# A last stage sorted into three segments, and half of a batch loaded on another queue

## What was changed

The last group gets a third segment. For each expert `half_row` is the row that is free after the first 256 tokens of the last batch: `count` sums them in one more column for that batch (four more matmuls), and `place` adds one operation on DVE. `rest_sizes` has 13 operations instead of 8, `SEG` is 24, and the arrays of `tile_rows` in the last group are 24x24. POOL fills larger constants at the start. Rows of the first three batches and of the half lie in the first 35 tiles, that is in pairs 0 to 17 (`HALF_PAIRS` is 18). The number of tiles stays 39.

The load of the first half of the last batch moves from ACT's list to SP's, behind the three `load_results` and ahead of the stores; it waits for pairs 0 to 17. ACT keeps the load of the second half, behind all pairs.

For pair 18 (`BY_TILES`, the last but one), the second tile's contraction goes to bank 5, and DVE moves the two tiles with one copy each, the first as soon as its own four matmuls are done. POOL waits for each tile by itself.

```diff
--- before.py
+++ after.py
@@ -65,7 +65,9 @@
     SPARE_ROW = E * CAP
     ROWS = SPARE_ROW + NSPARE * P
     NOWHERE = 1 << 20
-    SEG = 2 * E
+    SEG = 3 * E
+    HALF = T // 2
+    NT_HALF = ((EARLY + 1) * 2 * T + 2 * HALF + MOST) // P
 
     def group_of_pair(q):
         return max(g for g in range(G) if q >= PFIRST[g])
@@ -93,8 +95,10 @@
     HALVED = 0x5F3759DF
     STEPS = 3
     TABLES_AT = 1
+    BY_TILES = PAIRS - 2
     TANH_AT = PFIRST[2] + 2
     EARLY_PAIRS = pair_of(NT_EARLY - 1) + 1
+    HALF_PAIRS = pair_of(NT_HALF - 1) + 1
 
     ctx = ExitStack()
     with ctx, nc.allow_low_precision(reason="sums of whole numbers below 2**24, kept as integers"):
@@ -174,9 +178,13 @@
 
         srt = sb("srt", [P, N, E])
         sel = sb("sel", [P, N, E], u32)
-        pick = sb("pick", [P, B, 2, J + 1, E], bf16)
+        pick = sb("pick", [P, B, 2, J + 2, E], bf16)
         row0 = sb("row0", [P, B + 1, E])
         row0_127 = sb("row0_127", [P, E])
+        half_row = sb("half_row", [P, E])
+        half_up = sb("half_up", [P, E], i32)
+        til_half = sb("til_half", [P, E], i32)
+        low_half = sb("low_half", [P, E])
         slot_e = sb("slot_e", [P, B, J, E])
         slot_p = sb("slot_p", [P, B, 2, J, E])
         slots = sb("slots", [P, B, 2 * J], u32)
@@ -249,13 +257,17 @@
 
             return bank[1 + e % 2]
 
+        def o_of(q, i):
+
+            return bank[5][:, 0:D] if q == BY_TILES and i == 1 else o_ps[:, i * D:(i + 1) * D]
+
         def tab_of(g):
 
             return (yT_ps if g == 0 else eT_ps)[0:1, 0:2 * NT[g]]
 
         def pos_of(b):
 
-            return sc_of(b)[:, 0:(J + 1) * E].rearrange("p (j e) -> p j e", e=E)
+            return sc_of(b)[:, 0:(J + 2) * E].rearrange("p (j e) -> p j e", e=E)
 
         s_fpack, s_wq, s_lpack, s_bv = sem("s_fpack"), sem("s_wq"), sem("s_lpack"), sem("s_bv")
         s_rows = [sem(f"s_rows{b}") for b in range(B)]
@@ -288,6 +300,7 @@
         s_srt, s_sel, s_pick, s_pos, s_slote, s_row0, s_slotp, s_slots = (
             sem("s_srt"), sem("s_sel"), sem("s_pick"), sem("s_pos"), sem("s_slote"), sem("s_row0"), sem("s_slotp"),
             sem("s_slots"))
+        s_half_row = sem("s_half_row")
         s_full, s_rest, s_fillr, s_rowtab, s_tab_ps, s_tab = (
             sem("s_full"), sem("s_rest"), sem("s_fillr"), sem("s_rowtab"), sem("s_tab_ps"), sem("s_tab"))
         s_scat = [sem(f"s_scat{b}") for b in range(B)]
@@ -301,6 +314,7 @@
         s_back = [sem(f"s_back{i}") for i in range(NOB)]
         s_ga = [sem(f"s_ga{b}") for b in range(B - 1)]
         s_half_ga = [sem(f"s_half_ga{h}") for h in range(2)]
+        s_o_first, s_ob_first = sem("s_o_first"), sem("s_ob_first")
         s_part, s_part2, s_res, s_out = sem("s_part"), sem("s_part2"), sem("s_res"), sem("s_out")
 
         def loaded(q):
@@ -331,6 +345,13 @@
             n = 2 * J * P
             eng.dma_start(ga[:, b, :, :], y_tok[b * n:(b + 1) * n, :].rearrange("(p i) d -> p i d", p=P)
                           ).then_inc(s_ga[b], 16)
+
+        def load_half(eng, h, q_end):
+
+            for i in range(NOB):
+                eng.wait_ge(s_back[i], back(q_end, i))
+            rows = y_tok[(B - 1) * 2 * J * P:, :].rearrange("(p i) d -> p i d", p=P)
+            eng.dma_start(ga[:, B - 1, h * J:(h + 1) * J, :], rows[:, h * J:(h + 1) * J, :]).then_inc(s_half_ga[h], 16)
 
         @block.sync
         def _(sp):
@@ -406,6 +427,7 @@
                     fill_pads(sp, 0, SP_FILLS)
             for b in range(B - 1):
                 load_results(sp, b, EARLY_PAIRS)
+            load_half(sp, 0, HALF_PAIRS)
             for b in range(B - 1):
                 store_out(b)
             for h in range(2):
@@ -481,8 +503,11 @@
                         bounds_check=ROWS - 1).then_inc(s_scat[b], 16)
 
             def send_back(q):
-                pool.wait_ge(s_ob, q + 1)
                 for i in range(len(tiles_of(q))):
+                    if q == BY_TILES and i == 0:
+                        pool.wait_ge(s_ob_first, 1)
+                    else:
+                        pool.wait_ge(s_ob, q + 1)
                     nc.gpsimd.indirect_dma_start(
                         out=y_tok, out_offset=bass.IndirectOffsetOnAxis(ap=xt[:, q % NX, i, D:W].bitcast(u32), axis=0),
                         in_=ob[:, q % NOB, i, :], in_offset=None,
@@ -584,12 +609,6 @@
             def router_tanh():
                 act.wait_ge(s_distr, 1)
                 nc.scalar.activation(tanh_h[:], dist_r[:], ACT.Tanh, scale=0.5).then_inc(s_tanh, 1)
-
-            def load_half(h):
-
-                rows = y_tok[(B - 1) * 2 * J * P:, :].rearrange("(p i) d -> p i d", p=P)
-                act.dma_start(ga[:, B - 1, h * J:(h + 1) * J, :], rows[:, h * J:(h + 1) * J, :]
-                              ).then_inc(s_half_ga[h], 16)
 
             def scale_half(h):
                 act.wait_ge(s_half_ga[h], 16)
@@ -692,10 +711,7 @@
                     router_tanh()
             for b in range(1, B - 1):
                 scale_second(b)
-            for i in range(NOB):
-                act.wait_ge(s_back[i], back(PAIRS, i))
-            for h in range(2):
-                load_half(h)
+            load_half(act, 1, PAIRS)
             for h in range(2):
                 scale_half(h)
 
@@ -851,6 +867,10 @@
                 nc.vector.tensor_tensor(row0[:, b + 1, :], pos_of(b)[:, J, :], row0[:, b, :], ALU.add
                                         ).then_inc(s_row0, 1)
                 yield
+                if b == B - 1:
+                    nc.vector.tensor_tensor(half_row[:], pos_of(b)[:, J + 1, :], row0[:, b, :], ALU.add
+                                            ).then_inc(s_half_row, 1)
+                    yield
                 dve.wait_ge(s_slote, b + 1)
                 nc.vector.tensor_tensor(slot_p[:, b, :, :, :], pick[:, b, :, 0:J, :],
                                         slot_e[:, b, :, :].unsqueeze(1).to_broadcast([P, 2, J, E]),
@@ -963,21 +983,29 @@
 
 
                 dve.wait_ge(s_row0, B)
+                dve.wait_ge(s_half_row, 1)
                 nc.vector.tensor_tensor(all_up[:], row0[:, B, :], row0_127[:], ALU.subtract).then_inc(s_rest, 1)
+                nc.vector.tensor_tensor(half_up[:], half_row[:], row0_127[:], ALU.subtract).then_inc(s_rest, 1)
                 nc.vector.tensor_scalar(til[:], cnt_up[:], 7, None, ALU.logical_shift_right).then_inc(s_rest, 1)
-                dve.wait_ge(s_rest, 2)
+                dve.wait_ge(s_rest, 3)
                 nc.vector.tensor_scalar(til_all[:], all_up[:], 7, None, ALU.logical_shift_right).then_inc(s_rest, 1)
+                nc.vector.tensor_scalar(til_half[:], half_up[:], 7, None, ALU.logical_shift_right).then_inc(s_rest, 1)
                 nc.vector.tensor_tensor(low[:], til[:], taken[:, G - 2, :], ALU.max).then_inc(s_rest, 1)
-                dve.wait_ge(s_rest, 4)
+                dve.wait_ge(s_rest, 6)
+                nc.vector.tensor_tensor(low_half[:], til_half[:], low[:], ALU.max).then_inc(s_rest, 1)
                 nc.vector.tensor_tensor(n_seg[:, 0:E], low[:], taken[:, G - 2, :], ALU.subtract).then_inc(s_rest, 1)
-                nc.vector.tensor_tensor(n_seg[:, E:SEG], til_all[:], low[:], ALU.subtract).then_inc(s_rest, 1)
                 nc.vector.scalar_tensor_tensor(out=r_seg[:, 0:E], in0=taken[:, G - 2, :], scalar=float(P),
                                                in1=row0[:, 0, :], op0=ALU.mult, op1=ALU.add).then_inc(s_rest, 1)
-                nc.vector.scalar_tensor_tensor(out=r_seg[:, E:SEG], in0=low[:], scalar=float(P), in1=row0[:, 0, :],
+                nc.vector.scalar_tensor_tensor(out=r_seg[:, E:2 * E], in0=low[:], scalar=float(P), in1=row0[:, 0, :],
                                                op0=ALU.mult, op1=ALU.add).then_inc(s_rest, 1)
+                dve.wait_ge(s_rest, 7)
+                nc.vector.tensor_tensor(n_seg[:, E:2 * E], low_half[:], low[:], ALU.subtract).then_inc(s_rest, 1)
+                nc.vector.tensor_tensor(n_seg[:, 2 * E:SEG], til_all[:], low_half[:], ALU.subtract).then_inc(s_rest, 1)
+                nc.vector.scalar_tensor_tensor(out=r_seg[:, 2 * E:SEG], in0=low_half[:], scalar=float(P),
+                                               in1=row0[:, 0, :], op0=ALU.mult, op1=ALU.add).then_inc(s_rest, 1)
 
             def rest_rows():
-                dve.wait_ge(s_rest, 8)
+                dve.wait_ge(s_rest, 13)
                 in_turn(tile_rows(G - 1, n_seg[:], r_seg[:], SEG))
 
             def split_w1(e):
@@ -1063,6 +1091,13 @@
                     dve.wait_ge(s_yT_ps, pair_of(k - NY) + 1)
                 nc.vector.tensor_tensor(y[:, k % NY, :], h_ps[k % 2][:, F:2 * F], sg[:, k % NSG, :],
                                         ALU.mult).then_inc(s_y, 1)
+
+            def move_o_by_tiles(q):
+                dve.wait_ge(s_o_first, 1)
+                dve.wait_ge(s_back[q % NOB], back(q, q % NOB))
```

(15 more changed lines are left out.)

## The program it belongs to

```python
x = x + xattn(layernorm(x), ctx, ctx, Wq, bq, Wk, bk, Wv, bv)     # (4, 512, 128), 77 keys
t = layernorm(x).reshape(-1, 128)
probs = softmax(t @ router_w.T)
topk_w, sel = top_k(probs, 2)                                     # 2 of 8 experts
combine = (one_hot(sel, 8) * topk_w[..., None]).sum(axis=1)
h = einsum('td,eid->tei', t, w1)
y = h[..., 256:] * silu(h[..., :256])
x = x + einsum('tei,ehi,te->th', y, w2, combine)
```

## Where the time went without the edit

| What | Value |
| --- | --- |
| median of 3 runs | 134.6 us (134.55 to 137.45) |
| profiled execution | 134.71 us |
| its span | 132.8 us, mean granted TensorE clock 0.894 |
| PE, DVE, ACT, POOL busy | 76%, 62%, 53%, 60% of the span |

### Its profile

The page is one execution under the profiler, slowest core; times in us unless marked ns, Lnnn a source line. Parts: engine busy times, 40 slices in busy tenths (PEclk is TensorE's granted clock), DMA queues, the critical chain, the costliest instruction groups (busy, mean ns, idle before and its releaser), DMA issues. The chain is left out here.

```text
span 132.8 us, 2848 instructions
## 1 busy us (share of the span) xinstructions
PE 101.3 (76%) x561; PEld 78.8 (59%) x561; DVE 81.8 (62%) x359; ACT 70.3 (53%) x196; POOL 79.7 (60%) x105
## 2 busy tenths in 40 slices
PE   1598997798489273989899999999999999860000
PEld 1496985755245221768688888888778888650000
DVE  5649687589890694277645555575955555529732
ACT  5236279884974954374445444454444555517030
POOL 7333735874778578767877777665555556667000
PEclk9999999999955955599999999999999999998555
DMA  2889992111111144544553434333311110592462
GB/s 67 234 251 374 423 422 109 42 65 40 42 42 60 40 99 120 116 118 101 143 143 98 114 99 122 98 100 103 91 49 44 40 38 27 160 311 87 158 198 79
DMA packets 14568, 16.82 MB, mean 127 GB/s; under 512 B 2423, under 2 KB 11208, under 8 KB 14424
## 3 DMA queue, kind: packets, MB, share of 16 engines
q1 hardware_dynamic: 11416, 11.64, 29.0%
q0 software_dynamic: 2272, 4.22, 9.6%
q10 hardware_dynamic: 864, 0.79, 2.0%
HBM read 10.38 MB, written 6.71 MB: 129 GB/s over the span
## 5 line engine op out<-in xcount | busy, mean ns | idle before, releaser
L486 POOL DMA_INDIRECT y_tok<-ob,xt x39 | 37.9, 971 | 19.4 <-DVE ob L1072 11.2
L478 POOL DMA_INDIRECT x_sorted<-xn,slots x32 | 31.6, 988 | 14.3 <-issue 8.5
L621 ACT ACTIVATE sg<-bank 128x256 f32<-128x256 f32 x39 | 15.0, 385 | 30.3 <-PE bank L1268 29.4
L1064 DVE TENSOR_TENSOR y<-bank,sg 128x256 f32<-128x256 f32 x39 | 16.5, 423 | 13.4 <-PE bank L1277 8.5
L1286 PE MATMUL bank<-w,yT 128*128 x156 | 22.6, 287 | 2.4 <-ACT yT L628 1.3
L1286 PEld LDWEIGHTS bank<-w,yT 128*128 128x128 f32 x156 | 18.9, 191 | 9.0 <-issue 9.0
L1265 PE MATMUL bank<-w,xhT 128*128 x39 | 19.5, 499 | 0.9 <-ACT xhT L614 0.6
L1266 PE MATMUL bank<-w,xhT 128*128 x39 | 16.1, 413 | 0.0
L1268 PE MATMUL bank<-w,xlT 128*128 x39 | 15.9, 407 | 0.0
L1057 DVE TENSOR_TENSOR xlT<-bank,xhT 128x256 fp32r<-128x256 f32 (+1 forms) x20 | 8.3, 417 | 9.3 <-PE bank L1268 7.4
L628 ACT ACTIVATE yT<-bank 128x512 f32<-128x512 f32 (+1 forms) x20 | 11.8, 588 | 2.5 <-PE bank L1277 1.5
(11 more groups left out here) (170 smaller groups left out, 172.2 us busy)
## 6 DMA issues: line engine op xcount, KB each, us to landing
xt<-x_sorted SPq DMA_DIRECT2D x39, 64.5 KB, 1.9
w_raw<-w_cols SPq DMA_DIRECT2D x4, 512.0 KB, 7.6
w_raw<-y_tok SPq DMA_DIRECT2D x3, 512.0 KB, 5.6
x<-x_rows SPq DMA_DIRECT2D x4, 256.0 KB, 6.2
xT<-x_cols SPq DMA_DIRECT2D x4, 256.0 KB, 6.4
w<-w_cols SPq DMA_DIRECT2D x1, 1024.0 KB, 11.4
out<-res SPq DMA_DIRECT2D x3, 256.0 KB, 3.1
y_tok<-ob,xt POOLq DMA_INDIRECT x39, 2.4
```

Source lines behind the costliest of these rows:

```text
L478: nc.gpsimd.indirect_dma_start(out=x_sorted, out_offset=bass.IndirectOffsetOnAxis(ap=slots[:, b, i:i + 1], axis=0), in_=xn2[:, b * J + j, ...
L486: nc.gpsimd.indirect_dma_start(out=y_tok, out_offset=bass.IndirectOffsetOnAxis(ap=xt[:, q % NX, i, D:W].bitcast(u32), axis=0), in_=ob[:, q ...
L621: nc.scalar.activation(sg[:, k % NSG, :], h_ps[k % 2][:, 0:F], ACT.Silu).then_inc(s_sg, 1)
L1064: nc.vector.tensor_tensor(y[:, k % NY, :], h_ps[k % 2][:, F:2 * F], sg[:, k % NSG, :], ALU.mult).then_inc(s_y, 1)
```

## On the chip

The edit saved 0.8% of the run time.

The changed kernel takes 133.16 us (median of 20 runs, 132.58 to 134.44), the kernel before, measured beside it, 134.52 (20 runs). The ratio of the two is 0.992, with a 95% interval of 0.9899 to 0.9941: 1.1 us less by the ratio, 1.4 by the medians. The forecast was 133.1 us, 1.1% less. The profiled execution took 132.58 us, at a span of 130.6, so it is the quickest of the 20.

A forecast was written before the change was run, and what follows sets the result against it. TensorE bounds the loop, a chain of transfers the tail. Tail end 128.11 + 2.39 = 130.50, + 0.74 of loop = 131.24 against 132.80: 1.56 us less, 133.1 us (-1.1%); forecast 132.6 to 133.9 (chance 0.60), wider range 132.2 to 134.7.

The forecast's parts named there:

- The fills on POOL: POOL's larger first fills, before the loop: covered by its 2.29 us wait for DVE, no cost.
- the counting: Four small matmuls and one DVE addition for the last batch: some 0.1 us in the queue, nothing added.
- the sizes: Segment sizes on DVE in pair 0: 0.4 us more, hidden in DVE's 0.84 us wait for the first contraction.
- The table: Longer third table on DVE in pair 1: 0.74 us, paid in full by PE; ends 0.31 and 1.2.
- Rival (a): PE's pauses around the table cover its extra length: loop price 0.31 us or less, 132.6 us; chance 0.14.
- The sends' start: Pair 18 moved tile by tile in the tail: last three sends at 118.41, 119.69 and 120.97, each 0.51 us earlier.
- The early half: Last batch's first half on SP: issued at 120.75, landed by 124.8, added by 126.32, thus out of the tail.
- The last send: Tail: lands 3.1 us after its start (ends 2.1 and 3.5), at 124.07, when the other half is issued.
- the late half: Last batch's second half on ACT, in the tail: one load without its twin, 2.8 us (ends 2.5 and 4.0).
- rival (c): Tail: the early half holds the last sends back, up to 5.9 us for 3.1, so 2.8: 135.9 us; chance 0.06.
- rival (b): Tail: transfers keep their length, 3.5 us for the send and 3.85 for the half: 134.5 us; chance 0.13.
- one of my signs of being wrong: Tail: the prediction is wrong if the sends' landing grows past 3.5 us.

The follow-up runs named there:

- the early table: The changed kernel with the third table worked out on DVE before the loop and in pair 0: 132.82 us, ratio 0.9870.
- the control: The changed kernel run once more, unaltered, beside the kernel before: 133.23 us, ratio 0.9848.
- rows first: The early table, with SP's four fills of pad rows moved behind the loads of pairs 4 and 5: 132.84 us, ratio 0.9836.
- weights spread: The kernel of rows first, with the six DVE operations of the experts' weights spread over pairs 11 to 13: 132.05 us, ratio 0.9791.
- the half alone: The changed kernel without the tile-by-tile move, so third segment and early half only: 134.63 us, ratio 1.0012.
- The kernel with the small half: The changed kernel with the early load bringing 8 KB in place of 256 KB, order and waits kept: 132.02 us, ratio 0.9802.

## Looking back

### Why the prediction was right, step by step

**The range, the direction and the steps in the loop hold; the gain is 1.1 us by the ratio, forecast 1.5.** The fills on POOL, the counting and the sizes cost nothing that shows: after the sizes DVE still waits for the first contraction, 0.21 us in place of 0.84. The table is 0.73 us longer (forecast 0.74), and PE pays it in full in pair 2, in every profile that has it there (4.25 to 4.35 us in place of 3.53); the kernel with the segment alone is 0.7 us slower. Rival (a), the covered table, is out by pair 2. (It put PE's pauses at 1.2 us, where the rows give 7.09 - 6.12 = 0.97.) That nothing later gives it back was not quite so: pair 3 can be limited by the rows of pair 4, so it is 3.3 us in some profiles and 4.0 to 5.0 in others, by how far PE has come when SP's loads land. I had put pair 3's excess down to the table; the early table leaves it, and the earlier rows remove it.

**The sends' start holds.** Forecast: 118.41, 119.69 and 120.97 beside a contraction at 116.54; measured: 118.48, 119.76 and 121.03 beside 116.61, so within 0.01 us of it. Alone it brings 0.6 us (0.1 to 1.2; forecast 0.5).

**The early half holds; its load was late by 0.4.** I put its issue at 120.75; it left at 121.19, pair 17's last send having taken 4.0 us. It landed after 2.9 us, in time: DVE added it straight behind batch 2.

**The last send and the late half were mis-sized, the former too low in most profiles.** Forecast 3.1 and 2.8 us, sum 5.9; the first profile has 3.33 and 2.61, sum 5.94, but the control has 4.01 and 3.22, sum 7.23, and the five profiles with the early half of full size and the late half alone, where it is not doubled, have 3.81 and 3.06 on the mean. That is rival (c)'s mechanism at a quarter of its price (0.7 us above the 3.1, where the rival had 2.8); the late half is 0.3 us longer than forecast, not the 3.85 of rival (b). That the first profile meets the forecast sum is luck, as the other profiles of this tail show. A load beside the last send holds the send back by about 1 us (2.3 to 2.9 without, 3.3 to 4.0 with). My upper bound for the send, 3.5, was too low, and a landing past it was one of my signs of being wrong: the first profile keeps to it, but four of the other five with a load beside the send don't. The step was a term at the wrong size: I gave the send a sixth of an extra 3.0 us by its bytes, up to 0.5, and took 0.2; 8 KB cost nothing, 256 KB about 1 us, and twice the bytes took 3.39 us in all, so the cost doesn't go by bytes in that way. The rule of the Trainium skill that the prediction weighed ("DMA: Bandwidth & Descriptors", section "Queues, rings and completion order": an increment lands after every earlier write of its engine, across the queues) has the direction right, and agrees with the send's landing just behind the early half and with the quick landing where the load goes out later; it says nothing of the price, and runs here don't show whether it is by this rule or by sharing the engines that the send is late.

**So the gain is not from a late half that arrives sooner.** The sum of the two transfers is 6.86 us on the mean of the five, and 6.59 in the three kernels with two late loads: it is not shorter. What the tail gains is the 0.5 us of the sends and the one half of the last batch whose additions are done before. On the mean of the profiles with this tail (changed, changed again, early table, rows first, weights spread: 14.71 us) against the two with the old one (16.43) it is 1.7 us, where I had 2.3; less 0.73 of the loop that is 1.0, which is what the first ratio says (1.1); the control's ratio says 2.0. In the tail, by one profile each, the two parts of the change add up: the early half takes 0.8 us from the segments alone (16.59 to 15.80), the move tile by tile 1.0 from the kernel before (16.26 to 15.27). So the early half does little more than pay for its own table (0.73 us, and a ratio of 1.0012 for the two), and what the change gains is about what the move tile by tile takes from the tail. The first profile's larger tail gain, like its early start, is one execution.

What stays open is why the early half leaves and lands later in one execution of the same program than in another (pair 17's last send, which it waits for, took 3.98 us in the first profile and 4.37 in the control), and why the last send with the half alone landed 1.0 us behind the load.

### What to carry to other kernels

An extra chain on an engine that is not the bottleneck is free only as long as nothing that the bottleneck needs stands behind it: here the table's first 2.3 us cost PE 0.16 us in pair 2 (3.53 against 3.37 with the table early), and the next 0.73 cost 0.73; the weights in one go made pair 12 3.56 us long, spread over three pairs they left it at 3.06. The best version found spreads both such chains and takes 132.05 us, 2.1% under the kernel before (0.9753 to 0.9830). A transfer that is started early beside the one that the end waits for can take its time from that one; count the sum of both, and over more than one profile.

### What the runs showed of the hardware

A load of 256 KB issued from 0.6 us after to 0.1 us before the start of an indirect send of 64 KB made that send land 3.3 to 4.0 us after its start, in place of 2.3 to 2.9; a second such load beside it added nothing (3.39 us), and one of 8 KB cost nothing (2.47 us). With a store of 256 KB issued 0.15 to 0.7 us after the start, and no load, it took 2.5 to 2.9 us; with neither 2.3. The late half, one load of 256 KB beside two stores, took 2.6 to 3.7 us, and 3.8 to 4.2 beside another load that left 0.6 to 1.0 us before.

The start of the loop moved by up to 3.6 us between profiles of kernels whose code up to there is nearly the same (49.6 to 53.2 us), with the clock granted from 40 to 44 us (from 1.00, all at 2.4 GHz, to 0.56, mostly at 1.2); only a part of it reaches the later pairs. The kernel with the small half began 2.2 us before the changed kernel and its pair 4 only 1.5 us before (65.81 against 67.27), since PE had then to wait 0.62 us, until 62.93, for the rows of pair 4.
